# A graph layer's head in eight pieces, with the shift on GpSimd and x + h by accumulating DMAs

**Trace summary.** The page is one execution under the profiler, slowest core; times in us unless marked ns, Lnnn a source line. Parts: engine busy times, 40 slices in busy tenths (PEclk is TensorE's granted clock), DMA queues, the critical chain, the costliest instruction groups (busy, mean ns, idle before and its releaser), DMA issues.

```text
span 1224.7 us, 20881 instructions
## 1 busy us (share of the span) xinstructions
PE 956.5 (78%) x6178; PEld 753.8 (62%) x6178; DVE 1069.8 (87%) x1376; ACT 651.6 (53%) x1462; POOL 872.4 (71%) x851
## 2 busy tenths in 40 slices
PE   0005888888888888988888889888788789798884
PEld 0004675767575776757666667667576667577572
DVE  7937897999898998989989899899899899899872
ACT  4503464655555565555656565555556465555553
POOL 6457777777777777777777777777777777777700
PEclk9999898899998999999999999999999999999997
DMA  9351545454544444444535445454545355454400
GB/s 254 145 171 52 139 125 139 126 153 125 146 128 138 127 136 135 128 139 126 158 106 158 136 127 142 124 143 125 148 111 157 109 155 138 122 141 124 122 24 8
DMA packets 173443, 159.53 MB, mean 130 GB/s; under 512 B 19811, under 2 KB 151411, under 8 KB 173411
## 3 DMA queue, kind: packets, MB, share of 16 engines
q1 hardware_dynamic: 146819, 104.66, 29.3%
q0 software_dynamic: 26592, 54.51, 16.5%
HBM read 148.81 MB, written 10.29 MB: 130 GB/s over the span
## 4 chain that ended last, share of the span: by engine, by line
POOL 27%; PE 25%; DVE 15%; issue 14%; ACT 11%; DMA 6%; ACTq 1%; DVEq 0%; POOLq 0%; SPq 0%
POOL S L491 27%; PE DN L974 6%; PE DN L976 6%; DMA S<-hn_rows,gidx 5%; PE MT L967 4%; ACT MM L554 4%; DVE zM L761 3%; DVE MM L768 3%; PE MT L965 2%; ACT S L547 2%; DVE S L785 2%; PE zM L954 2%; ACT MM L511 1%; ACT ex L565 1%; PE PM L998 1%
## 5 line engine op out<-in xcount | busy, mean ns | idle before, releaser
L491 POOL DMA_INDIRECT S<-hn_rows,gidx x831 | 839.9, 1011 | 269.6 <-issue 247.8
L974 PE MATMUL DN<-OH,ex 128*128 128x128 f32 x1662 | 329.3, 281 | 1.9 <-DVE S L790 1.9
L976 PE MATMUL DN<-OH,S 128*128 128x128 f32 x1662 | 327.4, 279 | 0.0
L974 PEld LDWEIGHTS DN<-OH,ex 128*128 128x128 f32 x1662 | 259.9, 197 | 3.6 <-DVE S L790 3.4
L976 PEld LDWEIGHTS DN<-OH,S 128*128 128x128 f32 x1662 | 258.7, 196 | 0.0
L761 DVE TENSOR_TENSOR_SCAN zM<-cap,MM,zM 128x1920 f32<-128x1920 bf16 (+1 forms) x56 | 234.1, 4180 | 13.0 <-PE zM L954 10.7
L768 DVE TENSOR_TENSOR_SCAN MM<-cap,zM 128x1920 f32<-128x1920 bf16 (+1 forms) x56 | 230.2, 4111 | 1.9
L967 PE MATMUL MT<-MM,negI 128*128 128x512 f32 (+1 forms) x444 | 227.7, 596 | 0.0
L565 ACT ACTIVATE ex<-MT 128x512 f32<-128x512 f32 x222 | 121.3, 567 | 157.2 <-PE MT L967 157.2
L954 PE MATMUL zM<-ident,MM 128*128 128x128 f32 x831 | 121.6, 291 | 80.4 <-ACT MM L554 80.1
L785 DVE TENSOR_TENSOR S<-S 128x1024 f32<-128x1024 f32 (+1 forms) x112 | 123.7, 1146 | 68.5 <-DMA S<-hn_rows,gidx 67.0
(11 more groups left out here) (106 smaller groups left out, 848.0 us busy)
## 6 DMA issues: line engine op xcount, KB each, us to landing
S<-in_edge_attr SPq DMA_DIRECT2D x55, 960.0 KB, 6.1
cap<-cap_row SPq DMA_DIRECT2D x56, 480.2 KB, 4.0
S<-hn_rows,gidx POOLq DMA_INDIRECT x831
xw<-xh_rows SPq DMA_DIRECT2D x56, 64.0 KB, 1.9
hw<-hn_rows SPq DMA_DIRECT2D x56, 64.0 KB
out_rows<-res SPq DMA_DIRECT2D x56, 64.0 KB
S<-in_x SPq DMA_DIRECT2D x4, 768.0 KB, 7.0
xh_rows<-S SPq DMA_DIRECT2D x4, 768.0 KB, 3.3
```

The costliest lines, as they stand in the source:

```text
L491: gp.indirect_dma_start(S[:, c.row, j, :], None, hn_dram[:, :], bass.IndirectOffsetOnAxis(ap=gidx[:, c.slot, j:j + 1], axis=0)).then_inc(s ...
L974: pe.matmul(DN[:, 0:P], ex[:, c.par, j, :], OH[:, c.par, j, :], start=(j == 0), stop=(j == c.tiles - 1), skip_group_check=True)
L976: ins = pe.matmul(DN[:, P:2 * P], S[:, c.msg, j, :], OH[:, c.par, j, :], start=False, stop=(j == c.tiles - 1), skip_group_check=True)
```

**Old kernel.**

- time, median of 3 (lowest to highest): 1227.6 us (1227.4 to 1232.55)
- profiled execution: its own time, its span: 1226.52 us, 1224.7 us
- busy: VectorE, TensorE, GpSimd, ScalarE: 87%, 78%, 71%, 53%
- mean granted clock of TensorE: 0.961 of full speed
- first and last gather issued: 69.0 us, 1161.0 us
- DMA over the span: 159.53 MB, mean 130 GB/s

**Computes.**

```
h  = relu(layernorm(x))                                   # x: 6250 x 128
hn = relu((h - bn_mean) * rsqrt(bn_var + 1e-5) * bn_weight + bn_bias)
msg    = relu(hn[src] + edge_attr) + 1e-7                 # 106250 edges, sorted by dst
logits = msg * t
ex     = exp(logits - segment_max(logits, dst)[dst])
agg    = segment_sum(msg * ex / segment_sum(ex, dst)[dst], dst)
y      = relu(layernorm((agg + hn) @ W1 + b1) * ln_weight + ln_bias) @ W2 + b2
out    = x + (h + y)
```

**Patch.** The head works in eight pieces of 6 tiles (the last has 7), and all of x is loaded before the edge indices. h is written to the space of the tables, hn to another buffer, so x + h and hn no longer wait for each other. The scale and shift of the batch norm are computed on one partition and spread by a matmul into PSUM; VectorE multiplies by the scale from there, and GpSimd adds the shift for every piece. x + h is made by four accumulating DMAs, issued by GpSimd, of two pieces and one semaphore each. A second reciprocal in PSUM feeds the small product before the normalisation. ScalarE clears the tables once the four accumulating DMAs have landed, and VectorE waits for that before its first addition of gathered rows. The stores of hn are issued first; those of x + h come behind them, but for two. The third chunk of edges waits for the last pieces of x + h.

```
-            gp.memset(tab[:, :, :], 0.0).then_inc(s_tab0, 1)
+            def x_plus_h(a):
+                gp.wait_ge(s_h, 2 * a + 2)
+                n = tiles[2 * a] + tiles[2 * a + 1]
+                lo = 2 * a * XJ * H
+                gp.dma_start(S[:, X_SLOT[2 * a], 0:n, :].rearrange(tiles_flat),
+                             tab[:, :, :].rearrange("p a n -> p (a n)")[:, lo:lo + n * H], accum_op=ALU.add).then_inc(s_xh[a], 16)
+            gp.wait_ge(s_shift, 1)
             for q in range(XQ):
-                if q == XQ - 1:
-                    gp.wait_ge(s_hA, 1)
-                    gp.tensor_tensor(hq[0], hq[0], bnB_rows(0), ALU.add).then_inc(s_aff0, 1)
-                gp.wait_ge(s_h, q + 1)
-                gp.tensor_tensor(xq[q], xq[q], hq[q], ALU.add).then_inc(s_xh, 1)
+                gp.wait_ge(s_hA, q + 1)
+                gp.tensor_tensor(gq[q], gq[q], bn_rows(bnB, q), ALU.add).then_inc(s_aff, 1)
+                if q % 2:
+                    x_plus_h(q // 2)
             gp.wait_ge(s_hnp, 16 * (XQ + 1))
...
# SyncE
-            for q in range(XQ - 1):
-                store_xh(q)
-            for q in range(XQ - 1):
+            for q in range(4):
+                store_hn(q)
+            for q in range(2):
+                store_xh(q)
+            for q in range(4, XQ):
                 store_hn(q)
-            store_xh(XQ - 1)
+            sp.dma_start(hn_dram[N - XT:N, :], gq[XQ - 1][0:XT, XJ, :]).then_inc(s_hnp, 16)
+            for q in range(2, XQ):
+                store_xh(q)
...
-            sp.wait_ge(s_xhp[0], 16)
-            load_edges(Chunk(0, XS))
+            sp.wait_ge(s_xhp[XQ - 2], 16)
+            sp.wait_ge(s_xhp[XQ - 1], 32)
+            load_edges(Chunk(0, RING - 1))
...
# ScalarE
+            act.wait_ge(s_const, 6)
+            act.wait_ge(s_bn, 64)
+            act.activation(bnp[0:1, 3, :], bnp[0:1, 3, :], ACT.Sqrt, bias=eps_col[0:1, 0:1]).then_inc(s_std, 1)
+            deviation(0)
+            deviation(1)
+            for q in range(XQ):
+                if q > 0 and q + 1 < XQ:
+                    deviation(q + 1)
+                normalise(q)
+                if q == 1:
+                    act.wait_ge(s_bnP, 1)
+                    act.activation(bnB, MT[0][:, H:2 * H], ACT.Copy).then_inc(s_shift, 1)
+                if q >= 2:
+                    relu_hn(q - 2)
+            relu_hn(XQ - 2)
+            relu_hn(XQ - 1)
...
+            for a in range(XQ // 2):
+                act.wait_ge(s_xh[a], 16)
+            act.activation(tab[:, :, :].rearrange("p a n -> p (a n)"), zero_col[:, 0:1].to_broadcast([P, 2 * NW]),
+                           ACT.Copy).then_inc(s_tab0, 1)
...
# VectorE
+            def scale_and_shift(q):
                 n = tiles[q]
                 v.wait_ge(s_xsd, q + 1)
+                link(v.reciprocal(xrp[:, q, 0:n], xrs[:, q, 0:n]))
                 link(v.reciprocal(xrs[:, q, 0:n], xrs[:, q, 0:n]))
+                v.scalar_tensor_tensor(xnm[:, q, 0:n], xmv[:, q, 0:n, 0], -1.0, xrp[:, q, 0:n], ALU.mult, ALU.mult).then_inc(s_xsc, 1)
+            def times_scale(q):
+                v.wait_ge(s_shift, 1)
+                v.wait_ge(s_h, q + 1)
+                v.tensor_tensor(gq[q], hq[q], bnA.rearrange("p (a c) -> p a c", a=1).to_broadcast([P, tiles[q], H]),
+                                ALU.mult).then_inc(s_hA, 1)
...
-                affine(q)
+                if q + 3 < XQ:
+                    stats(q + 3)
+                if q + 2 < XQ:
+                    scale_and_shift(q + 2)
+                times_scale(q)
```

More of the change, by code:

```diff
@@ L29 @@
 LOOPS = (K - SLOTS) // SLOTS
+XQ = 8
+XJ = N // P // XQ
+X_SLOT = (3, 3, 4, 4, 5, 5, 2, 2)
 NB = 8
@@ L105, in build @@
         st = sb("st", [P, 6])
[L106 to L109, removed]
+        zero_col = sb("zero_col", [P, 1])
+        eps_col = sb("eps_col", [P, 1])
+        xst = sb("xst", [P, 2, XJ + 1, 6])
+        xmv = sb("xmv", [P, XQ, XJ + 1, 2])
+        xrs = sb("xrs", [P, XQ, XJ + 1])
+        xnm = sb("xnm", [P, XQ, XJ + 1])
         mv = sb("mv", [P, 8])
@@ L117, in build @@
         res = sb("res", [P, 2, H])
-        bnA, bnB = res[:, 0, :], res[:, 1, :]
         tile_dst = sb("tile_dst", [1, P], I32)
@@ L132, in build @@
         PM = pb("PM")
+        bnA = MT[0][:, 0:H]
+        xrp = MT[1][:, 0:XQ * (XJ + 1)].rearrange("p (q j) -> p q j", q=XQ)
+        bnB = res[:, 1, :]
         s_turn_sp = sem("sync_waited")
@@ L138, in build @@
         s_bn = sem("bn_loaded")
-        s_x = [sem(f"x_piece_loaded{q}") for q in range(4)]
+        s_x = [sem(f"x_piece_loaded{q}") for q in range(XQ)]
         s_xvar = sem("x_variance_ready")
@@ L143, in build @@
         s_h = sem("h_piece_ready")
-        s_xh = sem("x_plus_h_ready")
-        s_xhp = [sem(f"x_plus_h_stored{q}") for q in range(4)]
+        s_xh = [sem(f"x_plus_h_ready{a}") for a in range(XQ // 2)]
+        s_xhp = [sem(f"x_plus_h_stored{q}") for q in range(XQ)]
         s_par = sem("mlp_params_loaded")
@@ L158, in build @@
         s_hA = sem("h_times_A_ready")
-        s_aff0 = sem("hn_affine_done_first")
-        s_aff = sem("hn_affine_done")
+        s_bnr = sem("bn_rows_ready")
+        s_bnP = sem("bn_scale_broadcast")
+        s_shift = sem("bn_shift_copied")
+        s_aff = sem("hn_affine_summed")
         s_hn = sem("hn_piece_ready")
@@ L221, in build, with rows_of, bn_rows @@
         s_out = sem("result_stored")
-        XQ, XJ = 4, N // P // 4
         XT = N - XQ * XJ * P
[L226 to L233, removed]
+        tiles = [XJ] * (XQ - 1) + [XJ + 1]
+        xq = [S[:, X_SLOT[q], XJ * (q % 2):XJ * (q % 2) + tiles[q], :] for q in range(XQ)]
+        def rows_of(t, q):
+            return t[:, q * XJ * H:(q * XJ + tiles[q]) * H].rearrange("p (j c) -> p j c", c=H)
+        hq = [rows_of(tab[:, :, :].rearrange("p a n -> p (a n)"), q) for q in range(XQ)]
+        gq = [rows_of(top, q) for q in range(XQ)]
+        def bn_rows(b, q):
+            return b.rearrange("p (a c) -> p a c", a=1).to_broadcast([P, tiles[q], H])
         def piece(rows, q):
@@ L322, in load_x @@
                 sp.dma_start(xq[q][:, 0:XJ, :], piece(x, q)).then_inc(s_x[q], 16)
-            load_x(0)
+            for q in range(XQ):
+                load_x(q)
+            sp.dma_start(xq[XQ - 1][0:XT, XJ, :], x[N - XT:N, :]).then_inc(s_x[XQ - 1], 16)
+            sp.dma_start(xq[XQ - 1][XT:P, XJ, :], x[0:P - XT, :]).then_inc(s_x[XQ - 1], 16)
             FULL = (NB - 1) * RB * P
@@ L336, in _ @@
                              arr[E - rest:E].rearrange("(a n) -> a n", a=1)).then_inc(s_idx, 16)
[L337 to L344, removed]
             with nc.allow_non_contiguous_dma(reason="small parameter columns"):
@@ L370, in load_cap @@
                              .to_broadcast([P, CE + 1])).then_inc(s_capr[b], 16)
-            for u in range(XS):
+            for u in range(RING - 1):
                 load_edges(Chunk(0, u))
             def store_xh(q):
-                sp.wait_ge(s_xh, q + 1)
+                sp.wait_ge(s_xh[q // 2], 16)
                 sp.dma_start(piece(xh_dram, q), xq[q][:, 0:XJ, :]).then_inc(s_xhp[q], 16)
@@ L380, in store_hn @@
                 sp.wait_ge(s_hn, q + 1)
-                sp.dma_start(piece(hn_dram, q), hq[q][:, 0:XJ, :]).then_inc(s_hnp, 16)
-            for q in range(XQ - 1):
+                sp.dma_start(piece(hn_dram, q), gq[q][:, 0:XJ, :]).then_inc(s_hnp, 16)
+            for q in range(4):
+                store_hn(q)
+            for q in range(2):
                 store_xh(q)
-            for q in range(XQ - 1):
+            for q in range(4, XQ):
                 store_hn(q)
-            store_xh(XQ - 1)
+            sp.dma_start(hn_dram[N - XT:N, :], gq[XQ - 1][0:XT, XJ, :]).then_inc(s_hnp, 16)
+            for q in range(2, XQ):
+                store_xh(q)
             sp.dma_start(xh_dram[N - XT:N, :], xq[XQ - 1][0:XT, XJ, :]).then_inc(s_xhp[XQ - 1], 16)
-            store_hn(XQ - 1)
-            sp.dma_start(hn_dram[N - XT:N, :], hq[XQ - 1][0:XT, XJ, :]).then_inc(s_hnp, 16)
             sp.wait_ge(s_capc, 1)
@@ L471, in _ @@
             gp.memset(c15[:, :], 1.5).then_inc(s_const, 1)
-            gp.memset(tab[:, :, :], 0.0).then_inc(s_tab0, 1)
-            for q in range(XQ):
-                if q == XQ - 1:
-                    gp.wait_ge(s_hA, 1)
-                    gp.tensor_tensor(hq[0], hq[0], bnB_rows(0), ALU.add).then_inc(s_aff0, 1)
-                gp.wait_ge(s_h, q + 1)
-                gp.tensor_tensor(xq[q], xq[q], hq[q], ALU.add).then_inc(s_xh, 1)
+            gp.memset(eps_col[:, :], LNEPS)
+            gp.memset(zero_col[:, :], 0.0).then_inc(s_const, 1)
+            def x_plus_h(a):
[5 more added lines that the diff above has]
+            gp.wait_ge(s_shift, 1)
+            for q in range(XQ):
+                gp.wait_ge(s_hA, q + 1)
+                gp.tensor_tensor(gq[q], gq[q], bn_rows(bnB, q), ALU.add).then_inc(s_aff, 1)
+                if q % 2:
+                    x_plus_h(q // 2)
```

(60 more changed lines are left out.)

**Outcome.**

| | before | after |
|---|---|---|
| time, median of 4 (lowest to highest) | 1227.5 us (1226.29 to 1232.55) | 1211.34 us (1210.35 to 1216.01) |
| profiled execution: time, span | 1226.52, 1224.7 us | 1216.01, 1214.1 us |
| last ReLU of hn ends | 61.1 us | 40.1 us |
| last store of hn, from issue to landing | 6.55 us | 13.53 us |
| first gather, last gather | 69.0, 1161.0 us | 55.0, 1149.0 us |

The account below looks back on a forecast made before the run. The prediction took the kernel to be bound by how soon the gathers can begin: at about 46 us instead of 69.0, 23 earlier, so 1227.6 - 23 = 1205 us, range 1195 to 1220.

Parts of the forecast that it names:

- The start of the gathers moves the end one for one: GpSimd's stream of 831 gathers: it issues almost without a pause, so starting 23 us earlier ends the kernel 23 us earlier.
- ScalarE sets the pace of the new head, and the last ReLU ends at 40.5 us: Head: 19.3 us normalising, 6.1 ReLU, about 2 roots and copies, from near 11 until 38.5; last piece's tail adds 2.
- VectorE stood still beside GpSimd in the kernel before, and that goes away: Head before: VectorE operations stretched to 3.14 to 5.18 us beside GpSimd; clearing and additions leave GpSimd, scale goes into PSUM.
- The last store of hn lands in 5 to 6.5 us, as before: End of the head: the last piece's store takes 5 to 6.5 us, so the gathers start at about 46 us.
- these DMAs crowding the stores: Slower case, in the head: accumulating DMAs crowd hn's stores by 8 us each; gathers start at 75, time 1234; slower 0.07.
- The order of SyncE's queue: Follow-up rival, no chance given: edge loads and x + h stores ahead of hn's last stores keep landing at 11 us or more.
- Clearing the tables on ScalarE is off the path, ending near 61 us: Beside the early gathers: 12,756 columns, about 12 us, ending near 61, before the first 15 gathers are in.

**Why the prediction was right on the time and wrong on one term.**

The main cause of the gain: the 831 gathers, which GpSimd issues almost without a pause, start 14.0 us earlier (55.0 us instead of 69.0), and their stream is otherwise unchanged (1094.0 us from first to last, 1092.0 before). The kernel went from 1227.5 to 1211.34 us, ratio 0.9868 (0.9831 to 0.9906). The forecast was 1205 us, in a range from 1195 to 1220: the time missed by 6.3 us, the start of the gathers, forecast for 46 us, by 9.0. That the time missed by less than the start is no merit of the forecast: the 16.2 us gained exceed the 14.0 of the start by 2.2, within the interval (4.6 us to either side).

- *The start of the gathers moves the end one for one.* It did, as far as the intervals of the times can tell. Over the change and six variants of it and of the kernel before, the start moved by 9.9 to 23.9 us and the median time by 9.4 to 22.1, never more than 2.2 us apart.
- *ScalarE sets the pace of the new head, and the last ReLU ends at 40.5 us (38.5 and 2 for the last piece's tail).* It ended at 40.1. Normalising began at 10.3 us (11 forecast) and took 19.6 us (19.3 forecast). At the end ScalarE stood 2.6 us for GpSimd's last shift, which took 3.00 us by itself, where 2 us was forecast for the tail; small misses of both signs cancel.
- *VectorE stood still beside GpSimd in the kernel before, and that goes away.* This is the larger part of the shorter arithmetic. With the clearing moved to ScalarE and GpSimd's additions left out of the kernel before, and nothing else rebuilt, the last ReLU ended at 49.4 us instead of 61.1: 11.7 of 21.0 us. The other 9.3 belong to the rest of the change, and were not split further. The operands in PSUM are the smaller matter: with them in SBUF again, a product beside a shift took 3.35 us instead of 1.10, but the last ReLU ended only 2.5 us later and the first gather at 55.2 us. The Trainium skill, page "SBUF — State Buffer", section "Who interferes with whom", says that a VectorE instruction with two SBUF inputs contends with a GpSimd instruction that reads SBUF and that one with at most one SBUF input does not, outside the modes in which VectorE uses two ports; these 3.35 and 1.10 us agree. The condition matters: the 12-column addition of the kernel before has one SBUF input and took 4.44 us beside GpSimd's clearing, 0.19 without it. In which mode it ran no run here shows.
- *The last store of hn lands in 5 to 6.5 us, as before.* This is the step that failed: it took 13.5 us. The term was mis-sized by 7 to 8.5 us, most of the 9.0 between the forecast start of the gathers (46 us) and the measured one (55.0); issuing the store (0.4 us) and GpSimd's start behind its landing (0.9 us) were not in the sum. The accumulating DMAs caused it: left out (with them the h in x + h), the same store landed in 3.7 us, the gathers started at 45.1 us, and the kernel took 1202.78 us against 1224.85 for the one before on that chip. It is the adding, more than the bytes: with the same DMAs as plain copies (which leave x out of x + h) the store landed in 6.5 us and the kernel took 1207.65 us against 1226.77 before. The prediction had named these DMAs crowding the stores as its way to a slower kernel, by 8 us each; what they cost was about 10 us of landing in all (13.5 against 3.7), too little to turn the gain.
- *The order of SyncE's queue* was the rival for the long landing. Without the accumulating DMAs the same order lands hn in 3.7 us, so it costs nothing alone. With them, putting hn ahead of all else shortened the landing from 13.5 to about 9 us, but delayed the stores of x + h; the first gather waited for their slot until 59.1 us and the kernel took 1215.5 us.
- *Clearing the tables on ScalarE is off the path, ending near 61 us.* It ran from 49.6 to 60.4 us, and the first rows were added at 76.1.

Doing the additions on GpSimd again, in the new order, gave 1208.1 us, ratio 0.9861 (0.9831 to 0.9891): the store landed in 3.7 us but the last ReLU ended at 46.1, and the first gather went out at 51.1. So moving the additions to DMAs won 6 us of arithmetic and lost about 10 us of landing, 3.9 us of start in all; the two times can't be told apart within their intervals.

**What to carry to other kernels.**

A head like this ends when its last store has landed, so work moved from an engine to the DMA engines is only off the path if no store on the path runs beside it: count what the transfers behind and beside the last store occupy, not only when that store is issued. An accumulating DMA is to be priced by its engine time (here twice that of a copy of the same bytes). And before putting a store first in a queue, look at what else the next stage waits for: here a slot, which the stores sent to the back had to leave.

**What the runs showed of the hardware that was not expected.**

- The accumulating DMAs (SBUF to SBUF, float32, 768 to 832 KB) took 4.9 us of the 16 engines for a MB, as plain copies 2.4 us; they landed in 9.9 to 11.7 us against 6.2 to 8.7. The Trainium skill, page "Collectives: The Full Stack", section "The bandwidth ceiling: the fold count and why AG ≠ RS ≠ AR", says of ReduceScatter, a reducing transfer between cores, that it isn't the addition that costs but the second source read; the factor of two agrees, but no run here shows the reads themselves.
- Issuing such a DMA cost GpSimd 0.86 to 1.11 us, much like one gather (0.94).
- SyncE's issue of a load of edges took 7.91 us when hn's stores and the accumulating DMAs were under way, and kept the stores behind it from being issued.
